# Sixteen-head attention in a two-layer kernel: the output projection moved behind the next weighing, the softmax in passes over a whole tile

**Profile.** The page is one execution under the profiler, slowest core; times in us unless marked ns, Lnnn a source line. Parts: engine busy times, 40 slices in busy tenths (PEclk is TensorE's granted clock), DMA queues, the critical chain, the costliest instruction groups (busy, mean ns, idle before and its releaser), DMA issues. The chain is left out here.

```text
span 918.7 us, 24387 instructions
## 1 busy us (share of the span) xinstructions
PE 813.9 (89%) x9252; PEld 661.7 (72%) x9252; DVE 731.9 (80%) x1597; ACT 600.9 (65%) x1106; POOL 592.8 (65%) x731
## 2 busy tenths in 40 slices
PE   5699999899788888699998599999998879999996
PEld 4587878788667677699998587778787645555564
DVE  3688988788666666578885788889889859999996
ACT  2366777666544443277873166777676679999995
POOL 2344777755335545347777588689989878777551
PEclk9799999999999999899999889999999999999996
DMA  8464599700011212356762856300301120004000
GB/s 267 73 260 168 217 391 384 308 2 2 2 37 72 88 62 86 98 169 205 223 204 101 286 124 92 48 3 2 48 2 21 29 36 24 24 30 81 29 29 29
DMA packets 55634, 100.04 MB, mean 109 GB/s; under 512 B 10208, under 2 KB 36448, under 8 KB 55520
## 3 DMA queue, kind: packets, MB, share of 16 engines
q1 hardware_dynamic: 38672, 70.12, 22.7%
q0 software_dynamic: 15232, 27.80, 11.9%
q10 hardware_dynamic: 1616, 0.58, 0.3%
HBM read 35.04 MB, written 59.24 MB: 103 GB/s over the span
## 5 line engine op out<-in xcount | busy, mean ns | idle before, releaser
L578 POOL TENSOR_TENSOR sm_a<-sm_a,mx_a 128x616 f32<-128x616 f32 x128 | 158.1, 1235 | 101.6 <-DVE mx_a L972 100.2
L874 ACT ACTIVATE pr_a<-sm_a 128x616 f32<-128x616 f32 x128 | 91.6, 715 | 87.0 <-POOL sm_a L578 87.0
L1259 POOL DMA_INDIRECT slots<-sx,idx_f x64 | 65.0, 1015 | 70.6 <-DVE idx_f L1652 53.5
L1265 POOL DMA_INDIRECT mixed<-rep,qidx_f x80 | 78.0, 975 | 47.4 <-DVE rep L1759 24.2
L747 PE MATMUL pT_a<-ident,pr_a 128*128 128x128 f32 x640 | 97.6, 283 | 9.4 <-ACT pr_a L874 5.0
L972 DVE TENSOR_REDUCE mx_a<-sm_a 128x8 f32<-128x616 f32 x128 | 99.0, 773 | 0.0
L770 PE MATMUL pO_a<-aw,ot_a 128*128 128x256 f32 x256 | 73.1, 409 | 20.4 <-DVE ot_a L993 19.7
L747 PEld LDWEIGHTS pT_a<-ident,pr_a 128*128 128x128 f32 x640 | 72.0, 143 | 24.4 <-issue 17.0
L721 PE MATMUL pA_a<-sx,aw 128*128 128x128 f32 x512 | 72.6, 288 | 0.5 <-ACT sx L868 0.5
L770 PEld LDWEIGHTS pO_a<-aw,ot_a 128*128 128x128 f32 x256 | 43.9, 191 | 39.3 <-DVE ot_a L993 35.9
L721 PEld LDWEIGHTS pA_a<-sx,aw 128*128 128x128 f32 x512 | 66.5, 203 | 1.5 <-ACT sx L868 1.2
(11 more groups left out here) (348 smaller groups left out, 2517.0 us busy)
## 6 DMA issues: line engine op xcount, KB each, us to landing
slots<-sx SPq DMA_DIRECT2D x16, 2176.0 KB, 9.4
sx<-slots SPq DMA_DIRECT2D x40, 272.0 KB, 3.2
x<-x_in SPq DMA_DIRECT2D x4, 1024.0 KB, 11.2
x<-mixed POOLq DMA_DIRECT2D x4, 1024.0 KB, 10.1
out_x<-x SPq DMA_DIRECT2D x32, 128.0 KB, 1.7
rep<-gu_in SPq DMA_DIRECT2D x10, 256.0 KB, 4.6
aw<-aw_in SPq DMA_DIRECT2D x2, 1024.0 KB, 7.3
ha<-mixed SPq DMA_DIRECT2D x2, 1024.0 KB, 7.2
```

Of the source, the lines that this page charges most:

```text
L578: pool.tensor_tensor(heads, heads, mx[u][:, g, :].rearrange("p (h a) -> p h a", a=1).broadcast_to([P, HG, SK]), ALU.subtract).then_inc(shi ...
L874: act.activation(pr[u][:, g, 0:NS], sm[u][:, g, :], ACT.Exp).then_inc(exped, 1)
L1259: pool.indirect_dma_start(dram["slots"][:], bass.IndirectOffsetOnAxis(idx[:, at:at + 1], 0), rows[g % 2][:, j, :], None).then_inc(moved[g ...
L1265: pool.indirect_dma_start(dram["mixed"][:], bass.IndirectOffsetOnAxis(qidx[:, at:at + 1], 0), ys[q % 2][:, j, :], None).then_inc(out_moved ...
```

**Old kernel.**

| what | value |
|---|---|
| median of 3 runs (lowest to highest) | 919.96 us (917.55 to 921.17) |
| span of the profiled execution (no time of its own beside it is given) | 918.7 us |
| PE busy, share of the span | 813.9 us, 89% |
| DVE busy | 731.9 us, 80% |
| ACT busy | 600.9 us, 65% |
| POOL busy | 592.8 us, 65% |
| subtract of the largest, POOL L578, x128 | 158.1 us, mean 1235 ns |
| exponential, ACT L874, x128 | 91.6 us, mean 715 ns |
| largest, DVE L972, x128 | 99.0 us, mean 773 ns |
| mask, DVE L965, two groups of x64 | 50.4 and 50.3 us, means 791 and 790 ns |
| projection, PE L770, x256 | 73.1 us, mean 409 ns; 20.4 us idle before, 19.7 of it for `ot` |

**Computes.**

```python
def _L0_xattn_ref(v, k, q, mask, wq_w, ..., wo_w, wo_b):       # 16 heads of 16
    qh = _split_heads(q @ wq_w + wq_b, b, sq)                  # k, v alike, from the context
    logits = jnp.einsum('bhqd,bhkd->bhqk', qh, kh) / jnp.sqrt(jnp.float32(DEPTH))
    attn = jax.nn.softmax(logits + mask * NEG_BIG, axis=-1)
    out = jnp.einsum('bhqk,bhkd->bhqd', attn, vh)
    return out.transpose(0, 2, 1, 3).reshape(b, sq, D_MODEL) @ wo_w + wo_b
...
x = x + _L0_xattn_ref(ctx_1024, ctx_1024, _layernorm(x, axis=-1), mask_1x1xSxS2_fk1, ...)
x = x + _L0_ffn_ref(_layernorm(x, axis=-1), ...)
x = x + _L1_xattn_ref(_layernorm(x, axis=-1), ctx_1024, ctx_1024, mask_Bx1xSxS2_bk1, ...)
x = x + _L1_ffn_ref(_layernorm(x, axis=-1), ...)
```

**Change tried.**

- The projection goes into the lower half of `pA` and comes behind the weighing of the next tile; the weighing waits for the normalising of the tile before (`o_norm`) and no longer for the sum. The sum into `x` and its statistics come one step later, so VectorE has one step more at the end of a phase.
- Mask, largest, subtraction and exponential each take a whole tile (1232 columns) in one instruction where there were two. The largest comes directly behind the mask.
- The bias of the queries is added by two ScalarE activations of 128 columns each, between the copies of the turned probabilities, and no longer by one VectorE addition.

Cut from the diff are the shapes of `sm` and `mx`, semaphore counts that follow from the above, and places at the edges of the phases where another bank is used (`pS` or `pO` for `pA`).

```diff
...
@@ -572,11 +572,11 @@
                 pool.memset(pr[u][:, :, NS:CK * P], 0.0).then_inc(padded, 1)
             pool.memset(powers[:], -0.5).then_inc(powers_ok, 1)
 
-            def shift(t, u, g):
-                pool.wait_ge(maxed, G * t + g + 1)
-                heads = sm[u][:, g, :].rearrange("p (h k) -> p h k", k=SK)
+            def shift(t, u):
+                pool.wait_ge(maxed, t + 1)
+                heads = sm[u][:].rearrange("p (h k) -> p h k", k=SK)
                 pool.tensor_tensor(heads, heads,
-                                   mx[u][:, g, :].rearrange("p (h a) -> p h a", a=1).broadcast_to([P, HG, SK]),
+                                   mx[u][:].rearrange("p (h a) -> p h a", a=1).broadcast_to([P, HEADS, SK]),
                                    ALU.subtract).then_inc(shifted, 1)
 
             def bias(t):
...
@@ -716,6 +715,7 @@
             def queries(t, u):
                 pe.wait_ge(xt_sb, t + 1)
                 count(pe, q_sb, t)
+                count(pe, added, t - 3)
                 for g in range(G):
                     for k in range(G):
                         mm = pe.matmul(pA[:, D + g * P:D + (g + 1) * P], aw[:, k, g * P:(g + 1) * P],
...
@@ -749,7 +748,7 @@
                 mm.then_inc(pt_ps, 1)
 
             def weigh(t, u):
-                count(pe, added, t)
+                count(pe, o_norm, t)
                 for g in range(G):
                     pe.wait_ge(pt_sb, J * t + g + 2)
                     for r in range(2):
@@ -766,14 +765,16 @@
 
             def project(t, u):
                 pe.wait_ge(o_norm, t + 1)
+                pe.wait_ge(q_sb, min(t + 4, T))
+                count(pe, added, t)
                 for k in range(G):
-                    mm = pe.matmul(pO[:, 0:D], ot[u][:, k * P:(k + 1) * P], aw[:, k, 3 * D:4 * D],
+                    mm = pe.matmul(pA[:, 0:D], ot[u][:, k * P:(k + 1) * P], aw[:, k, 3 * D:4 * D],
                                    start=(k == 0), stop=(k == G - 1), skip_group_check=True)
                 mm.then_inc(projected, 1)
 
             def turn_first():
 
-                pe.wait_ge(masked, G * T)
+                pe.wait_ge(masked, T)
                 for j in range(ST):
                     pe.wait_ge(first_normed, j + 1)
                     for k in range(G):
...
@@ -830,17 +831,17 @@
                     head_turn()
                 if layer == 1 and t == T:
                     head_offset()
-                if has(-1):
-                    project(t - 1, 1 - u)
-                if layer == 1 and t == T:
-                    head_up()
                 if layer == 1 and t == TOTAL:
-                    pe.wait_ge(q_sb, t + 3)
+                    pe.wait_ge(o_norm, t)
                     total()
                 if has(2):
                     scores(t + 2, u)
                 if has(0):
                     weigh(t, u)
+                if has(-1):
+                    project(t - 1, 1 - u)
+                if layer == 1 and t == T:
+                    head_up()
                 if layer == 1 and t == -3:
                     keep_busy(pe, sb, pO, 1)
                 if layer == 1 and t == -2:
...
@@ -867,11 +867,19 @@
                 count(act, q_ps, t - 1)
                 act.activation(xt[u], spare_half(t), ACT.Copy).then_inc(xt_sb, 1)
 
-            def exp(t, u, g):
-                act.wait_ge(shifted, G * t + g + 1)
-                if g == 0:
-                    count(act, pt_ps, J * (t - 1))
-                act.activation(pr[u][:, g, 0:NS], sm[u][:, g, :], ACT.Exp).then_inc(exped, 1)
+            def q_out(t, u):
+                act.wait_ge(q_ps, t + 1)
+                count(act, scored, t - 1)
+                for g in range(G):
+                    last = act.activation(q[u][:, g * P:(g + 1) * P], pA[:, D + g * P:D + (g + 1) * P], ACT.Identity,
+                                          bias=bqkv[:, 0, g:g + 1])
+                last.then_inc(q_sb, 1)
+
+            def exp(t, u):
+                act.wait_ge(shifted, t + 1)
+                count(act, pt_ps, J * (t - 1))
+                act.activation(pr[u][:, :, 0:NS].rearrange("p g (b n) -> p g b n", b=ROWS_OF_HEADS),
+                               sm[u][:].rearrange("p (b g n) -> p g b n", b=ROWS_OF_HEADS, g=G), ACT.Exp).then_inc(exped, 1)
 
             def pt_out(t, u, j):
                 if j == 0:
@@ -899,15 +907,16 @@
                 if has(0):
                     pt_out(t, u, 0)
                     pt_out(t, u, 1)
+                if has(2):
+                    q_out(t + 2, u)
+                if has(0):
                     pt_out(t, u, 2)
-                if has(1):
-                    exp(t + 1, 1 - u, 0)
                 if has(3):
                     xt_out(t + 3, 1 - u)
+                if has(1):
+                    exp(t + 1, 1 - u)
                 if layer == 0 and 0 <= t - SPLIT_FROM < PIECES:
                     round_weights(t - SPLIT_FROM)
-                if has(1):
-                    exp(t + 1, 1 - u, 1)
                 if has(4):
                     norm(t + 4, u)
 
...
@@ -956,29 +965,21 @@
 
         @block.vector
         def _(dve):
-            def mask(t, u, g):
+            def mask(t, u):
                 dve.wait_ge(scored, t + 1)
-                count(dve, exped, G * (t - 2) + g + 1)
-                if layer == 1 and t % TB == 0 and g == 0:
+                count(dve, exped, t - 1)
+                if layer == 1 and t % TB == 0:
                     dve.wait_ge(s_m, 2 * (t // TB) + 2)
                 every = sb["mask"][:, t if layer else t % TB, :].rearrange("p (a b k) -> p a b k", a=1, b=1)
-                dve.tensor_tensor(sm[u][:, g, :].rearrange("p (b h k) -> p b h k", b=ROWS_OF_HEADS, k=SK),
-                                  pS[:, :, g * QS:(g + 1) * QS].rearrange("p b (h k) -> p b h k", k=SK),
-                                  every.broadcast_to([P, ROWS_OF_HEADS, HQ, SK]),
+                dve.tensor_tensor(sm[u][:].rearrange("p (b h k) -> p b h k", b=ROWS_OF_HEADS, k=SK),
+                                  pS[:, :, 0:G * QS].rearrange("p b (h k) -> p b h k", k=SK),
+                                  every.broadcast_to([P, ROWS_OF_HEADS, G * HQ, SK]),
                                   ALU.min if layer else ALU.add).then_inc(masked, 1)
 
-            def largest(t, u, g):
-                dve.wait_ge(masked, G * t + g + 1)
-                dve.tensor_reduce(mx[u][:, g, :], sm[u][:, g, :].rearrange("p (h k) -> p h k", k=SK),
+            def largest(t, u):
+                dve.wait_ge(masked, t + 1)
+                dve.tensor_reduce(mx[u][:], sm[u][:].rearrange("p (h k) -> p h k", k=SK),
                                   AX.X, ALU.max).then_inc(maxed, 1)
-
-            def q_out(t, u):
-                dve.wait_ge(q_ps, t + 1)
-                count(dve, scored, t - 1)
-                dve.tensor_tensor(q[u][:].rearrange("p (g n) -> p g n", g=G),
-                                  pA[:, D:2 * D].rearrange("p (g n) -> p g n", g=G),
-                                  bqkv[:, 0, :].rearrange("p (g a) -> p g a", a=1).broadcast_to([P, G, P]),
-                                  ALU.add).then_inc(q_sb, 1)
 
             def refine(t, u):
                 dve.wait_ge(recips, t + 1)
@@ -995,7 +996,7 @@
             def add(t):
                 dve.wait_ge(projected, t + 1)
                 dve.wait_ge(biased, t + 1)
-                dve.tensor_tensor(X[:, t, :], pO[:, 0:D], X[:, t, :], ALU.add).then_inc(added, 1)
+                dve.tensor_tensor(X[:, t, :], pA[:, 0:D], X[:, t, :], ALU.add).then_inc(added, 1)
 
             def stats(t, u):
                 dve.wait_ge(added, t + 1)
...
@@ -1091,42 +1092,35 @@
                     split_router()
                 if layer == 1 and t == -4:
                     mask_of(0)
-                if has(1):
-                    largest(t + 1, 1 - u, 0)
-                if layer == 0 or t >= 0:
-                    aside(t)
+                if has(-2):
+                    add(t - 2)
                 if has(-1):
                     refine(t - 1, 1 - u)
                     normalise(t - 1, 1 - u)
-                if has(2):
-                    q_out(t + 2, u)
-                if has(1):
-                    largest(t + 1, 1 - u, 1)
+                if layer == 1 and t == TOTAL:
+                    scales()
+                if has(-2):
+                    stats(t - 2, u)
+                if layer == 0 or t >= 0:
+                    aside(t)
+                if has(-2):
+                    gather(t - 2, u)
                 if layer == 1 and t in (-2, -1):
                     aside(-3 if t == -2 else t)
                 if layer == 0 and t == T:
                     for j in range(ST - 1):
                         low_first(j)
-                if has(-1):
-                    add(t - 1)
+                if layer == 0 and t == T + 1:
+                    low_first(ST - 1)
                 if layer == 1:
                     first_units(t)
```

(44 more changed lines are left out.)

**Forecast.** The prediction took a ring from weighing through inversion, projection and sum to the next weighing to bound each step, with TensorE nearly full. Gains of 12.4 and 14.6 us, less about 2, made 25 us: 895 us, between 882 and 911.

**After the run.** Run time went down by 1.7%.

The changed kernel took 903.6 us (median of 4 runs, 901.79 to 906.27) beside 920.56 us before: a ratio of 0.9829, with a 95% interval of 0.9801 to 0.9857. A second set of runs gave 904.13 and 919.89 us, ratio 0.9823 (0.9800 to 0.9847). So the change is faster by 1.7 to 1.8%, some 16 us, where 25 us were forecast.

The account below looks back on a forecast made before the run.

Parts of the forecast that it names:

- The ring: Each attention step: weighing, Ln and Exp on ScalarE, three VectorE operations ending in ot, projection, sum, next weighing; the change opens it.
- The step of 5.9 us that TensorE was to need: TensorE's time per attention step once the ring is open, with a 0.2 us wait for query copies: about 5.9 us.
- 6.05 us a step in the first layer and 6.25 in the second: Expected attention steps after the change, from 6.45 and 6.72 us; extra VectorE and ScalarE work keeps the second layer longer.
- The gain by layers, 12.4 us in the first and 14.6 in the second: Time saved over each layer's attention phase: 31 x 0.40 us in the first, 31 x 0.47 us in the second.
- The forecast that this work would hold the second layer near 6.25 us: Second layer's attention: extra work of VectorE and ScalarE keeps the step near 6.25 us.
- The scores' wait for the query copies: Scores right behind the turning wait for queries that ScalarE copies in two activations; a new wait put at 0.2 us.
- The 0.47 us a step that the projection was to stop waiting: TensorE's projection waits for ot, 14.1/30 = 0.47 us a step as weight loads see it; claimed winnable.
- The 0.16 us of the weighing's wait for the sum: TensorE's weighing waits some 0.16 us for the sum; claimed winnable, since afterwards the weighing needs ot alone.
- Whole passes and a lighter VectorE: VectorE loses 0.41 us of query bias and perhaps 0.15 us per 0.80 us half, dropping to some 5.9 us.
- The 2 us for the longer way of the first tile and the last sum: About 2 us off the gain: the first tile passes the softmax whole and the last sum comes a step later.
- The strongest other side: Query-copy wait and uncut mask-to-exponential chain cost 0.8 us a step against 0.63 removed: 925 us; slower by over 0.5%: 0.07.

**Why the prediction was right, and a third of the gain was missing.**

The main cause of the measured 903.6 us is the moved projection, with the sum one step later and the order of VectorE's queue that goes with it. With these alone, the softmax passes in halves and the query bias on VectorE as before, the kernel took 897.3 us and, in a second set of runs, 898.6 us, beside 919.0 and 919.9 us before the change. The rest of the change took back about 6 us: the query bias on ScalarE makes the scores wait. That is most of the some 9 us by which the gain fell short of the forecast 25. No run moves the projection and keeps VectorE's old order, so the shares of the two are known only from the other side: new orders of the queues without the move reach 910.4 us (next item).

- The ring. The prediction said that a step was bound by weighing, inversion, projection, sum and next weighing, and that the change opens it. That held: the projection's idle time fell from 20.4 to 1.1 us, and the common step, which had been 6.45 us and more with side work, became 6.24 us. But the ring was described too short. In most steps it ran through the whole order of VectorE's queue, masks, largest and side work included. With VectorE's side work moved behind the normalising and the query bias on ScalarE, and the projection left where it was, the first layer's step fell from 6.45 to 6.16 us. In the second layer a like ring ran through ScalarE: with its norm for the MLP taken out from in front of the logarithm too, most steps of 6.43 us became 6.16 us. That last kernel took 910.4 us, 9 us under the kernel before. Of these, 3.5 us come with the query bias on ScalarE by itself (915.5 us), so the two new orders give about 5 us. The first of them alone shortened the first layer's steps and left the time where it was, at 914.5 us.
- The step of 5.9 us that TensorE was to need, and with it 6.05 us a step in the first layer and 6.25 in the second. This is the term that was mis-sized, and the prediction has no sum that leads to 5.9. The change runs at 6.24 us in both layers; over whole phases it is 193.7/31 = 6.25 and 195.8/31 = 6.32 us. TensorE's own list shows why, against a step of 6.16 us before. From the last turning to the scores it took 1.50 us with the projection between and now takes 0.66 us; from the weighing to the next turning it took 1.88 us and with the projection there takes 2.85 us, 0.97 us more; the turning itself takes 0.05 us less. 6.16 - 0.84 + 0.97 - 0.05 = 6.24 us. With the query bias on VectorE the 0.66 us are 0.46 us and the step 6.04 us. So a step without a wait of the matmuls for `ot` wins 0.1 us by the move when VectorE adds the bias, and loses 0.1 us when ScalarE does; the 0.3 us between 6.45 and 6.16 us are what the opened ring gives.
- The gain by layers, 12.4 us in the first and 14.6 in the second. The two profiled executions give 5.6 and 12.1 us, and only 2.6 us in the first layer where both have a step of 10 us in it. So most of the gain lies in the second layer, where the kernel before had steps of 6.6 to 7.6 us with side work. The forecast that this work would hold the second layer near 6.25 us is borne out on the average: its phase is 195.8 us with steps of 6.24 us, and still 195.6 us with the moved projection alone and steps of 6.04 us. The 5 us between these two kernels all lie in the first layer (193.7 and 188.7 us, 196.7 and 191.7 us in the second profiled execution of each).
- The scores' wait for the query copies, put at 0.2 us. With one copy of 0.38 us in place of two activations that take 0.63 us, and the bias left out, the step was 5.99 us. So it is 0.25 us beyond what one copy costs: the size of the wait was nearly right. What was wrong were the figures set against it. The 0.47 us a step that the projection was to stop waiting is the wait of the weight loads, which stands over part of the time in which the engine has other work; the matmuls waited 6.4 us over the same 30 steps, 0.21 us each, and in the steps of 6.16 us not at all. The 0.16 us of the weighing's wait for the sum brought nothing: from the scores to the weighing it is 0.74 us before and after (208.08 to 208.82 us, 208.58 to 209.32 us).
- Whole passes and a lighter VectorE, which were to bring the step down. They bring nothing that the time shows: with the passes in halves again the changed kernel took 902.9 us at the same 6.24 us a step. On the old order they would have cost much: alone, they took the kernel to 978.7 us, since the whole largest then stands between the sum and the next inversion. In the new order the largest comes ahead of the sum, and the step is the same with it whole or in halves.
- The 2 us for the longer way of the first tile and the last sum. Outside the two phases the span went from 918.7 - 407.2 = 511.5 us to 900.5 - 389.5 = 511.0 us, and the first three steps of the first layer took 18.5 us before and 18.2 us after: nothing was paid.
- The strongest other side, 0.8 us a step for the query copies and the uncut chain against 0.63 us removed, 925 us. By its own figures this is 0.17 us in 62 steps, 10.5 us, so some 930 us; 925 us count one layer. It did not come. The chain from mask to exponential ends 2.0 us ahead of the turning that reads it (the exponential at 208.95 + 1.25 us, the turning at 212.17 us) and costs nothing in the common step; the copies cost 0.25 us.

That the time came within the stated range is in part luck: the prediction had the removed wait too large and the query copies about right, missed that side work lay in the ring, and the gain from opening that ring made up for a part.

ScalarE's price for the two copies can be read from the Trainium skill too, "ScalarE: Activation LUTs", section "What ACT_TABLE_LOAD costs": an activation with a pointer as bias takes about 280 ns + 0.833 ns a column, one with immediates 186 ns + 0.833 ns, and neighbours overlap by about 93 ns. By that, as an estimate, two of 128 columns take 0.68 us and one of 256 takes 0.40 us; the traces have 0.63 and 0.38 us, so they agree within 0.05 us.

A version that beats both kernels is the moved projection alone, at 0.977 to 0.978 of the kernel before. With the query bias on VectorE but whole passes, the step is the same 6.04 us and the time, 900.1 us, is told apart neither from it nor from the changed kernel. What is left open: how the bias could be had in the time of one copy, which would give the step of 5.99 us. ScalarE and VectorE taking half of the queries each at the same time wasn't tried, since both halves lie in one PSUM bank.

**What to carry to other kernels.**

In a software-pipelined kernel, find the ring that sets the step by following the order of every engine's queue, not the data alone: work that no one waits for still lengthens the ring if it stands in front of a link of it, and the same work costs the ring nothing where the engine waits anyway. Check it in every phase, since the time moves only when the next ring is open too. When a ring is opened, look at once for what the next instruction of the freed engine will wait for, and keep the producer of that wait short: here a copy that was hidden behind a projection came to the front when the projection left. Merging passes to save their fixed cost pays only if the engine's load, and not its order, sets the step; here it brought nothing in one order and cost 6.4% in the other.

**What the runs showed of the hardware.**

Sharing a PSUM bank is a dependency in time even where the bytes differ. In the changed kernel the projection uses columns 0 to 255 of `pA` and the queries 256 to 511; with the queries one group earlier, TensorE's matmuls stood still for the sum that reads the other half, 0.17 us a step (11.0 us in all, 0.9 us in the changed kernel), and the kernel took 906.4 us. These waits are in the program. The Trainium skill gives their reason in "PSUM — Partial Sum Buffer", section "PSUM bank collisions raise a hardware error": two engines on one bank and the same quadrant of 32 partitions at once raise an error, whatever the columns. No run here shows such a collision.

A step of 8 to 10 us comes and goes with the execution amid a long run of even ones, in the first layer always at the same place. In 9 of the 14 profiled executions TensorE stands still for 1.8 to 2.5 us in the 23rd step, in the middle of a group of matmuls, and the profile names nothing that it waits for. In the kernel before it is this:

```profile
...
179.26 0.44 PE L747 MATMUL pT_a<-ident,pr_a 128*128 128x128 f32 x2 [2.45 <-issue]
...
```

Less than 1 us behind it the granted clock falls; it is 0.57 on the average from 180 to 184 us, so TensorE ran at 1.2 GHz for most of that stretch, and at 2.4 GHz again afterwards: the step takes 9.97 us. The changed kernel has no such stop in its first profile, and in its second one of 1.93 us with a granted clock of 0.50 from 176 to 178 us and a step of 9.98 us. Other executions have the stop and no fall of the clock, and steps of 8.1 to 8.7 us there. The kernel with one query copy has a second stop, of 2.44 us, in the second layer (clock 0.50 from 544 to 546 us, step 10.34 us). Why TensorE stops is open. Such a step is 2 to 4 us longer than its neighbours, as much as the differences between the better variants here, so their steps say more than their medians.
